# Products of field pairs: the second input tile loaded by one transfer of 1 MB instead of four of 256 KB

## The chip, the cores and the metric

The kernel runs on the 8 cores of one Trainium2 chip, each with an eighth of the batch and nothing exchanged between them. The metric is the device time of the slowest core in microseconds, the median of three runs: 200.47 us, the runs lying between 200.16 and 201.32 us.

## The reference

The input is 2048 rows, each seen as 32 fields by 64 numbers. For each row the product of every pair of the 64 numbers is formed, field by field, and the pairs p < q are kept:

```
x   = inputs.reshape(-1, 32, 64)
xt  = transpose(x, (0, 2, 1))                 # batch, 64, 32
had = einsum('bhd,bmd->bhmd', xt, xt)         # batch, 64, 64, 32
had = had.reshape(B, 32, 64, 64)
y   = had[:, :, iu, ju].reshape(B, -1)        # iu, ju = triu_indices(64, k=1)
```

There are 2016 products of float32 for each of 32 fields, so the output (66 MB on each core) is some thirty times the input (2.1 MB on each core). Each output is one multiplication.

## The kernel before

**Tiling.** A core has 256 rows of the batch, in two tiles of 128, one row to a partition. A tile's input is 2048 float32 on each partition (8 KB), 1 MB in all. The 64 numbers of a field group are split into two halves of 32 (a and b). A tile's work is eight units in this order: four units of the "square" (half a by half b, 4 MB each), two of "triangle0" (pairs within half a, 3968 KB each) and two of "triangle1" (pairs within half b). So there are 16 units, each written to one of five buffers in turn (`BUFFERS`, `products0` to `products4`).

**VectorE** (the block `dve`, lines 117 to 149) computes the units one after the other, with one multiplication (line 130) for each step of a unit. Before the first unit of the second tile it waits for every load of that tile (lines 135 to 137). From the sixth unit on it waits before each unit until all stores of the buffer's last unit have landed (line 140). Within the very first unit it waits at each step for those loads of tile 0 that the step needs (lines 145 to 147).

**SyncE** (`sp`, lines 151 to 165) issues two of tile 0's loads first (`SP_LOADS`: loads 0 and 2, of 128 and 256 KB), and then all stores in the order of the pieces: it waits until piece k is computed (line 160) and issues its store (line 161). The first four units are cut into pieces (`FIRST_STORES`): unit 0 is cut into four pieces of 256 KB (the fields of its first step one pair at a time) and six of 512 KB, later units into fewer and larger ones, and all from unit 4 on are one store each. At the very end it waits for all stores.

**ScalarE** (`act`, lines 107 to 115) computes nothing. It issues loads 1 and 3 of tile 0 (128 and 512 KB, `ACT_FIRST_LOADS`), and then the loads of tile 1, each behind a wait on `piece_computed` (line 114): load 4 behind the first piece, load 5 behind the second, 6 behind the third, 7 behind the fourth (`ACT_LATER_LOADS`). These are the same events that release the first four stores on SyncE.

`LOADS` gives each load as (tile, first row group, last row group), 256 bytes to a row group on each partition. The host lays the input out load by load (in `kernel`, the loop over `LOADS` that fills `rows_of`), so that a load's rows lie one behind the other in memory, and each partition receives one contiguous row: 1 KB in loads 0 and 1, 2 KB in load 2, 4 KB in load 3, and 2 KB in loads 4 to 7.

What the loads of ScalarE and the transfers of SyncE share is the set of 16 DMA engines: SyncE's transfers show in the profile as queue q1, ScalarE's as queue q10.

Of the kernel before, what the change touches and what calls it, by code (L numbers as in the profile page):

```python
# [21 lines left out]
BUFFERS = 5  # L22


LOADS = ((0, 0, 4), (0, 4, 8), (0, 8, 16), (0, 16, 32), (1, 0, 8), (1, 8, 16), (1, 16, 24), (1, 24, 32))
SP_LOADS = (0, 2)
ACT_FIRST_LOADS = (1, 3)
ACT_LATER_LOADS = ((1, 4), (2, 5), (3, 6), (4, 7))


FIRST_STORES = (
# [32 lines left out]
def build(nc: bass.Bass, x_dram: bass.AP, out_drams: dict):  # L64
    TILES, X = x_dram.shape[0], x_dram.shape[1] // P
    F, halves, D = max(j1 for _, _, j1 in LOADS), 2, 32
    ROW = halves * D
# [26 lines left out]
    with ExitStack() as ctx:  # L94
        x = ctx.enter_context(nc.sbuf_tensor("x", [P, TILES * X], F32))
        products = [ctx.enter_context(nc.sbuf_tensor(f"products{b}", [P, UNIT], F32)) for b in range(BUFFERS)]
        rows_loaded = [ctx.enter_context(nc.semaphore(f"rows_loaded{n}")) for n in range(len(LOADS))]
        piece_computed = ctx.enter_context(nc.semaphore("piece_computed"))
# [3 lines left out]
        def load(engine, n):  # L102
            t, j0, j1 = LOADS[n]
            rows = bass.AP(x_dram.tensor, (t * X + j0 * ROW) * P, [[(j1 - j0) * ROW, P], [1, (j1 - j0) * ROW]])
            engine.dma_start(x[:, t * X + j0 * ROW:t * X + j1 * ROW], rows).then_inc(rows_loaded[n], 16)  # L105

        @block.scalar
        def _(act):

            for n in ACT_FIRST_LOADS:  # L110
                load(act, n)
            for pieces, n in ACT_LATER_LOADS:

# [4 lines left out]
        def _(dve):  # L118
# [13 lines left out]
            for u, (t, part, _) in enumerate(units):  # L132
                if t > 0 and units[u - 1][0] < t:

                    for n, (loaded_tile, _, _) in enumerate(LOADS):
                        if loaded_tile == t:
# [4 lines left out]
                for _, _, piece_steps, skipped, fields in pieces_of(u):  # L141
                    for n in piece_steps:
                        if u == 0 and skipped == 0:

                            for m, (loaded_tile, j0, _) in enumerate(LOADS):
                                if loaded_tile == 0 and n * BAND <= j0 < (n + 1) * BAND:
# [68 lines left out]
```

How the kernel before makes its waits and increments, by code:

```python
        @block.scalar  # L107
        def _(act):
            for n in ACT_FIRST_LOADS:
                load(act, n)
            for pieces, n in ACT_LATER_LOADS:
                act.wait_ge(piece_computed, pieces)
                load(act, n)
# [1 line left out]
        @block.vector  # L117
# [9 lines left out]
                              [[TILES * X, P], [0, fields], [dj * ROW + dd, count], [1, columns]])  # L127
                out = bass.AP(products[u % BUFFERS], starts[part][n] + skipped * count * columns,
                              [[UNIT, P], [count * columns, fields], [columns, count], [1, columns]])
                return nc.vector.tensor_tensor(out, in0, in1, MULT)
            for u, (t, part, _) in enumerate(units):
                if t > 0 and units[u - 1][0] < t:
                    for n, (loaded_tile, _, _) in enumerate(LOADS):
                        if loaded_tile == t:
                            dve.wait_ge(rows_loaded[n], 16)
                if u >= BUFFERS:
                    dve.wait_ge(piece_stored[u % BUFFERS], 16 * stores_from(u % BUFFERS, u))
# [1 line left out]
                    for n in piece_steps:  # L142
                        if u == 0 and skipped == 0:
                            for m, (loaded_tile, j0, _) in enumerate(LOADS):
                                if loaded_tile == 0 and n * BAND <= j0 < (n + 1) * BAND:
                                    dve.wait_ge(rows_loaded[m], 16)
                        last = multiply(u, n, skipped, fields)
                    last.then_inc(piece_computed, 1)
```

## Time and profile before

| what | us |
|---|---|
| median of three runs | 200.47 |
| the profiled execution, its own time | 200.32 |
| its span, slowest core (7) | 198.5 |
| spans of the eight cores | 196.8 to 198.5 |
| VectorE busy on core 7 | 144.7 |
| mean rate of the DMA engines over the span | 343 GB/s |

The span runs from the first to the last instruction of a core; the execution's own time holds 1.8 us more, which lie around the span. VectorE is the only engine that computes. It begins at 4.2 us and ends at 150.5 us; what follows is the draining of the stores. In the profile a "packet" is one record of a DMA engine, and the page counts 6337 of them, of which 704 are under 512 bytes: 16 for each of the 44 transfers. The page's rows of bytes per slice are GB/s, moved by all 16 DMA engines of the core together. The share of DMA in a stretch is the time of all records in it over 16 times the stretch; records of one engine can overlap a little, so that it reads up to 1.06.

### The profile page before, as it was taken

The page shows a single profiled execution, that of the slowest core. Times are in us where ns is not written, and L with a number is a line of the kernel's source. Part 1 is how long each engine was busy: PE and PEld are TensorE (multiplying, and loading weights), DVE is VectorE, ACT ScalarE, POOL GpSimd, SP SyncE. Part 2 cuts the span into 40 slices and gives each one's busy share as a digit, 9 for nine tenths or more (in the row PEclk, how much of TensorE's full clock was granted, in tenths as well). Part 3 has the DMA queues.
Part 4 walks back from the last instruction along what each step waited for, and adds up shares of the span by engine and source line. Part 5 has one row for each costly group of instructions (what it writes and reads, how often), then busy time and mean ns, then how long its engine had stood idle before and what let it go on. Part 6 is the DMA issues. An engine that isn't in the chain of part 4 may idle for free.

```text
span 198.5 us, 199 instructions; the slowest of 8 cores (196.8 to 198.5 us)
## 1 busy us (share of the span) xinstructions
DVE 144.7 (73%) x122; POOL 0.2 (0%) x4
## 2 busy tenths in 40 slices
DVE  1999999999999999999999999999793000000000
POOL 0000000000000000000000000000000000000000
DMA  5999999999999999999999999999999999999994
GB/s 126 295 383 365 343 347 357 358 350 358 355 379 358 352 358 358 320 371 333 377 342 350 370 337 356 370 343 350 363 343 355 358 352 358 345 358 333 371 339 198
DMA packets 6337, 68.17 MB, mean 343 GB/s; under 512 B 704, under 2 KB 960, under 8 KB 4032
## 3 DMA queue, kind: packets, MB, share of 16 engines
q1 hardware_dynamic: 5472, 66.46, 95.7%
q10 hardware_dynamic: 864, 1.70, 2.9%
q14 instruction: 1, 0.01, 0.0%
HBM read 2.10 MB, written 66.06 MB: 343 GB/s over the span
## 4 chain that ended last, share of the span: by engine, by line
DVE 53%; DMA 22%; DVEq 1%; SPq 0%; issue 0%
DVE products L130 53%; DMA square_dram<-products 19%; DMA x<-x_dram 3%; DVEq L94 1%; SPq L105 0%; DVEq L140 0%
## 5 line engine op out<-in xcount | busy, mean ns | idle before, releaser
L130 DVE TENSOR_TENSOR products<-x 128x256 f32<-128x256 f32 (+4 forms) x122 | 144.7, 1263 | 5.8 <-DMA x<-x_dram 4.5
L195 POOL MEMSET const-bfloat16-1.0<- 128x1 bf16 x1 | 0.1, 101 | 0.0
L195 POOL MEMSET const-uint8-127<- 128x1 uint8 x1 | 0.1, 101 | 0.0
L195 POOL MEMSET const-float32-0.0<- 128x1 f32 x1 | 0.1, 98 | 0.2 <-issue 0.2
L195 POOL MEMSET const-float32-1.0<- 128x1 f32 x1 | 0.1, 98 | 0.0
## 6 DMA issues: line engine op xcount, KB each, us to landing
triangle_dram<-products SPq DMA_DIRECT2D x8, 3968.0 KB, 35.5
square_dram<-products SPq DMA_DIRECT2D x4, 4096.0 KB, 36.0
square_dram<-products SPq DMA_DIRECT2D x14, 512.0 KB, 9.7
square_dram<-products SPq DMA_DIRECT2D x4, 1024.0 KB, 14.1
square_dram<-products SPq DMA_DIRECT2D x2, 2048.0 KB, 17.5
square_dram<-products SPq DMA_DIRECT2D x4, 256.0 KB, 6.0
x<-x_dram ACTq DMA_DIRECT2D x4, 256.0 KB, 6.5
x<-x_dram ACTq DMA_DIRECT2D x1, 512.0 KB, 6.7
```

Of the source, the lines that this page charges most:

```text
L94: with ExitStack() as ctx:
L130: return nc.vector.tensor_tensor(out, in0, in1, MULT)
L195: nc = bacc.Bacc("TRN2", target_bir_lowering=False, num_devices=CORES)
```

## The change

Loads 4 to 7 become one load, load 4, of all 32 row groups of tile 1. ScalarE issues it behind the first piece, and its three later waits and loads are gone. As the host lays out the input by `LOADS`, each partition's row of the load is contiguous, 8 KB long. The semaphores `rows_loaded` go from eight to five, and VectorE's waits before the second tile from four to one. Nothing else in the kernel differs.

```diff
-LOADS = ((0, 0, 4), (0, 4, 8), (0, 8, 16), (0, 16, 32), (1, 0, 8), (1, 8, 16), (1, 16, 24), (1, 24, 32))
+LOADS = ((0, 0, 4), (0, 4, 8), (0, 8, 16), (0, 16, 32), (1, 0, 32))
 SP_LOADS = (0, 2)
 ACT_FIRST_LOADS = (1, 3)
-ACT_LATER_LOADS = ((1, 4), (2, 5), (3, 6), (4, 7))
+ACT_LATER_LOADS = ((1, 4),)
```

## Rows read from the trace of the kernel before

**Rows 1.** The page: busy time, the busy tenths, and GB/s in 40 slices.

```profile
DVE 144.7 (73%) x122; POOL 0.2 (0%) x4
DVE  1999999999999999999999999999793000000000
...
DMA  5999999999999999999999999999999999999994
GB/s 126 295 383 365 343 347 357 358 350 358 355 379 358 352 358 358 320 371 333 377 342 350 370 337 356 370 343 350 363 343 355 358 352 358 345 358 333 371 339 198
```

**Rows 2.** Stretches of core 7: length, busy of each engine, PE clock, DMA share, GB/s.

```profile
4.00:8.00 4.00, 3.51 (x5) 0.00 (x0) 1.00 0.96 265
8.00:12.00 4.00, 4.00 (x5) 0.00 (x0) 1.00 1.01 332
12.00:16.00 4.00, 4.00 (x4) 0.00 (x0) 1.00 1.04 412
16.00:20.00 4.00, 4.00 (x5) 0.00 (x0) 1.00 1.03 356
...
40.00:100.00 60.00, 60.00 (x52) 0.00 (x0) 1.00 1.01 354
...
150.00:190.00 40.00, 0.54 (x1) 0.00 (x0) 1.00 1.00 352
```

**Rows 3.** The last store, issued at 150.6: KB, us to landing.

```profile
triangle_dram<-products SPq DMA_DIRECT2D x1, 3968.0 KB, 47.6
```

**Rows 4.** The chain of waits: start us, us, what.

```profile
1.16 5.80 DMA x<-x_dram
...
67.33 0.05 DVEq L140
```

**Rows 5.** VectorE's waits: us in total, times, longest us.

```profile
DVE products L130 <- DMA x<-x_dram: 4.5, 2, 4.2
DVE products L130 <- DMA square_dram<-products: 1.3, 1, 1.3
```

**Rows 6.** The beginning in order of time: start us, us, what.

```profile
4.93 0.35 SPq L161 DMA_DIRECT2D square_dram<-products  x1
4.94 0.36 ACTq L105 DMA_DIRECT2D x<-x_dram  x1
...
6.98 13.71 DVE L130 TENSOR_TENSOR products<-x 128x1024 f32<-128x1024 f32 x12 [0.27 <-DMA x<-x_dram]
```

**Rows 7.** Loads 3, 4 and 7, issued at 1.1, 4.94 and 6.7: KB, us to landing.

```profile
x<-x_dram ACTq DMA_DIRECT2D x1, 512.0 KB, 6.7
...
x<-x_dram ACTq DMA_DIRECT2D x1, 256.0 KB, 5.3
...
x<-x_dram ACTq DMA_DIRECT2D x1, 256.0 KB, 7.9
```

**Rows 8.** Core 7, 8 to 12 us, by queue: packets, MB, share of 16 engines.

```profile
q1 hardware_dynamic: 373, 0.68, 51.7%
q10 hardware_dynamic: 364, 0.65, 49.0%
```

**Rows 9.** Core 5, 8 to 12 us, ScalarE's queue (2 KB rows).

```profile
q10 hardware_dynamic: 420, 0.77, 50.6%
```

**Rows 10.** 14 to 16 us, 4 KB stores alone: core 7, then core 5.

```profile
q1 hardware_dynamic: 228, 0.82, 104.1%
...
q1 hardware_dynamic: 228, 0.82, 100.9%
```

**Rows 11.** Stretches of core 0, then of core 5, columns as in rows 2.

```profile
4.00:8.00 4.00, 2.78 (x5) 0.00 (x0) 1.00 0.98 244
8.00:12.00 4.00, 4.00 (x4) 0.00 (x0) 1.00 1.06 382
...
16.00:20.00 4.00, 4.00 (x4) 0.00 (x0) 1.00 1.02 356
...
8.00:12.00 4.00, 4.00 (x5) 0.00 (x0) 1.00 1.06 405
```

## The prediction

> **What bounds the kernel now.** I read the page first. VectorE is busy for 144.7 us and is done well before the end, while the DMA engines are busy in nine tenths or more of every slice but the first and the last [rows 1]. The chain of waits names VectorE for half of the span, but that is the path that releases the last store. What counts is what lies in front of that store: issued at 150.6 us it lands 47.6 us later [rows 3], and its own 4.06 MB would need only 11 us at 356 GB/s. So some 36 us of older stores are queued before it, and VectorE could be many microseconds later without moving the end. VectorE waits for a store once, for 1.3 us, and for loads 4.5 us in all [rows 5].
>
> The stretches then tell how the bytes flow. There are four phases [rows 2]. Up to 8 us the engines are filling: 265 GB/s from 4 to 8 us. From 8 to 12 us core 7 moves 332 GB/s, at a full share of 1.01. From 12 to 16 us it moves 412. From 16 us to the end it moves 352 to 356, at a full share too, whatever the size of the stores. The last phase holds over nine tenths of the bytes. The bytes are fixed, so the time is the total of four phases at the rate of each, and only a change of a rate, or an engine left without work, can change it.
>
> **The change part by part.**
>
> *Issue and waits on ScalarE.* Three waits and three issues of about 0.36 us [rows 6] go. ScalarE computes nothing, nobody waits for it but the loads, and SyncE issues its stores at the same time as before (4.93 against 4.94 for the load, each on its own sequencer). Worth 0; no cover is needed.
>
> *VectorE's wait before tile 1.* Four waits become one, on its line before 67.33 us [rows 4]. The four loads have long landed there: the last is issued at 6.7 and lands 7.9 us later, at 14.6 [rows 7]. The waits are passed in a few hundredths of a microsecond, in an engine with some 36 us of backlog behind it. Worth 0. For the new load to matter here it would have to land 52 us later than the old ones.
>
> *Tile 0's loads in front of it.* The new load is issued at 4.94, as load 4 was, on the queue that still holds load 3, which lands at 1.1 + 6.7 = 7.8 us. Load 2 is on the other queue; it is issued at 1.16 and takes 5.80 us, to 6.96 [rows 4], and VectorE's second step starts at 6.98 behind it [rows 6]. Where an engine has finished its part of load 3 early, it now takes a row of 8 KB where it took one of 2 KB, before it returns to load 2 or to the first store. If every one of load 2's last two rows met such a row, that is 2 times 6 KB at about 39 us per MB (below), or 0.5 us more for load 2. It is hidden: from 6.98 VectorE makes a 512 KB piece in 13.71 / 12 = 1.14 us [rows 6], or 459 GB/s, faster than any phase drains, and at that time the engines hold 1 MB of load and 1 MB of first pieces, which take them 2.1 / 0.39 = 5.4 us. Only a delay of VectorE of more than about 5 us would leave them idle. Bounds 0 and 0.5 us of VectorE, 0 at the end.
>
> *The load itself.* The same 1.05 MB now comes in 128 rows of 8 KB instead of 512 of 2 KB. This is the only term. What a MB costs an engine is the share times 16 times the stretch, over the MB:
> - 2 KB rows of loads, core 7, 8 to 12 us: 0.490 x 64 / 0.65 = 48 us per MB [rows 8].
> - the same on core 5: 0.506 x 64 / 0.77 = 42.1 [rows 9].
> - 4 KB rows of stores alone, 14 to 16 us: 1.041 x 32 / 0.82 = 40.6 on core 7 and 1.009 x 32 / 0.82 = 39.4 on core 5 [rows 10].
>
> No row shows 8 KB rows while the engines are the limit. Going from 2 to 4 KB takes off 2.7 on core 5, so an overhead for each row that halves again would take off another 1.3 or so: 38, an estimate. For the load that gives 1.05 x (42.1 - 38) / 16 = 0.27 us with core 5's figures, and with core 7's (48 to about 39) 1.05 x 9 / 16 = 0.6 us. Core 7's 48 holds slow reads, whose number need not fall with the rows. I take 0.3, near the undisturbed row.
>
> *Does that arrive at the end?* The rate falls from 412 to 356 at about 16 us while the row size stays 4 KB [rows 2], so something beyond the engines is the limit from there. If what it allows depends on time, bytes moved earlier are bytes gained, and the 0.3 us arrives whole. If it is a store of credit in bytes, the gain only brings the fall forward and 0 arrives. Bounds 0 and 0.6; I keep 0.3, since core 7, with 332 GB/s from 8 to 12 us, and core 0, with 382, are both at 356 from 16 to 20 us [rows 2, 11]: the one that had moved less got no longer fast phase.
>
> The Trainium skill ("HBM Reference", section "Specifications (TRN2)") gives about 358 GB/s as what one core gets when both cores of a memory stack stream. The 352 to 356 of this trace from 16 us on agree, the 412 from 12 to 16 us do not. Were the rule in force from the start, the load's gain would be 0 and the time 200.5.
>
> *Order between the queues.* From 8 to 12 us the two queues moved 373 and 364 records [rows 8], so the engines take them in turn, a row of each. With 8 KB rows against 2 KB the load takes about four fifths of the bytes and lands after about 1.31 / 0.39 = 3.4 us, at 11 to 12 us instead of 14.6; the first four stores land later than before, up to about 13 or 14 us. Their buffer is wanted again only by the sixth unit, tens of microseconds later. Worth 0.
>
> **The sum.** 200.32 (the profiled execution) - 0.3 = 200.0; span 198.2. That execution lay 0.15 under the median of 200.47, so the forecast of the median is 200.2.
>
> **The rivals.**
>
> *No gain at the end.* The credit case: 200.5, within 0.5% as well. For it speaks the sharp fall at 16 us on a full share; against it, what the term above says.
>
> *Faster: each load has a cost of its own on the engines, and the small rows cause the slow records.* The stretch 8 to 12 us of core 7 lacks 4 x (1 - 332 / 412) = 0.8 us against the next one, and the half of the stretch before it in which the loads can have been there lacks 2 x (1 - 265 / 412) = 0.7. If all of this came from the four loads and went with them, the gain would be 1.5 us: 199.0. Against it: core 5 moves 405 GB/s with the same loads [rows 11], and 14 to 16 us is full with 512 KB stores one behind the other [rows 10], so a transfer of its own does not empty the engines. The time is also set by the slowest core. The Trainium skill ("DMA: Bandwidth & Descriptors", section "Bandwidth") has the rule to batch transfers to at least 1 MiB, and its fit of 2.0 us plus the bytes at 436 GB/s (section on the anatomy of one DMA) would make 10.4 us of the four loads and 4.4 of the one, 6 us saved and 194.5, were the transfers one after the other. The trace disagrees on this: loads issued 0.6 us apart are in flight together, each 5.3 to 7.9 us to landing.
>
> *Slower: reads in a bunch are slow.* The stretches that are nearly all loads are the slowest: 244 GB/s on core 0 from 4 to 8 us at a share of 0.98 [rows 11], 265 on core 7. Today's loads are mixed half and half with stores in the stretch that follows. The new one makes about 7 to 11 us four fifths reads, on all eight cores at once. If its 1.31 MB (with the stores between) went at 244 GB/s instead of 382 (core 0 from 8 to 12), that is 5.4 us instead of 3.4: 2 us later, 202.4, for the store stream behind would be pushed back whole. It decides from 1.31 / (3.4 + 1.0) = 298 GB/s downward. For it: a full share at 244 means slow records, not missing work. Against it: the slow time is also when the very first reads run, and the rates rise at about 8 us on all cores while reads are still half.
>
> *The change doesn't do what it says*: an 8 KB row could be carried as several records. Stores of 31 KB rows count one record a row, so I give it no weight; it would be 200.5.
>
> **How the numbers follow.** About 0.5%, 1.0 us here, is what a measurement can tell from no change, so faster means under 199.5, slower over 201.5. Forecast 0.62, at 200.2 with its own range of 199.8 to 200.6; no gain 0.13, at 200.5; the faster rival 0.11, at 199.0, nearly all of it under the bound; the slower one 0.14, at 202.4, of which 0.12 is over the bound. So 0.12 faster, 0.76 same, 0.12 slower. The range: 199.4 to 201.4 holds the first two with the scatter of the runs (0.7 us down to 0.9 up around the middle) and leaves most of both outer rivals outside.
>
> **What would show it.** In the changed kernel: ScalarE's load of 1 MB lands 6 to 8 us after 4.94; from 8 to 12 us its queue moves most of the bytes in few records, and its cost per MB is near 38 to 40 (the term is right) or near 42 to 48 (no gain). The mean of core 7 from 8 to 12 us is near 400. VectorE's second step starts between 6.9 and 7.5, the rate from 16 us on is again 352 to 356, and the last store is again some 47 us in flight. Slower is right if 8 to 12 us shows under 300 GB/s at a full share; the faster rival, if 4 to 8 us rises above 300. The forecast is wrong if the rate of the last phase changes by more than 0.5%: it has nine tenths of the bytes, and nothing in my sum touches it.

## The result: slower by 0.33%, where a small gain was forecast

In runs of both kernels side by side the kernel after took 201.27 us (median of 19 runs, 200.90 to 202.09) and the kernel before 200.66 us (19 runs). The ratio is 1.0033 with a 95% interval of 1.0020 to 1.0047: 0.4 to 0.9 us slower. The forecast was 200.2 us where the kernel before took 200.47, a gain of 0.3 us.

The page of the kernel after, slowest core 4: span, GB/s in 40 slices, and ScalarE's queue (records, MB, share of 16 engines).

```profile
span 199.3 us, 195 instructions; the slowest of 8 cores (198.2 to 199.3 us)
...
GB/s 104 252 392 358 352 349 355 357 352 357 357 382 357 344 369 338 363 350 363 338 366 335 355 368 348 368 335 362 348 348 360 338 363 344 363 338 376 338 357 178
...
q10 hardware_dynamic: 432, 1.70, 3.2%
```

The same line of the page of the kernel before:

```profile
q10 hardware_dynamic: 864, 1.70, 2.9%
```

The same bytes, the same busy VectorE (144.8 us), and ScalarE's queue has half its records, 432. But its 1.70 MB now take 3.2% of the engines instead of 2.9%: fewer rows, and more time for them. The second slice fell from 295 to 252 GB/s [rows 1].

The stretches of core 4 of the kernel after (length, VectorE, GpSimd, PE clock, DMA share, GB/s).

```profile
4.00:8.00 4.00, 2.50 (x4) 0.00 (x0) 1.00 0.93 233
8.00:12.00 4.00, 3.92 (x4) 0.00 (x0) 1.00 0.97 304
12.00:16.00 4.00, 4.00 (x4) 0.00 (x0) 1.00 1.04 403
16.00:20.00 4.00, 4.00 (x5) 0.00 (x0) 1.00 1.03 346
40.00:100.00 60.00, 60.00 (x51) 0.00 (x0) 1.00 1.02 357
150.00:190.00 40.00, 1.64 (x5) 0.00 (x0) 1.00 1.00 352
```

The loss lies before 20 us; the long phase behind it is as it was [rows 2]. The slowest core of one execution is not the best comparison, so I take the mean over the eight cores' rows, in stretches of 2 us:

```
GB/s, mean of 8 cores    6-8   8-10  10-12  12-14  14-16  16-18
before                   307    379    368    420    407    376
after                    295    293    368    413    394    351
```

From 8 to 10 us the kernel after moves 86 GB/s less, which is 0.17 MB; over 6 to 18 us it is 0.29 MB, and at 354 GB/s that is 0.8 us. The measured loss is 0.4 to 0.9 us. These rates come from one execution of each kernel. The two queues from 8 to 10 us (records, MB, share of 16 engines), core 0 of the kernel before, then of the kernel after:

```profile
q10 hardware_dynamic: 210, 0.39, 53.3%
q1 hardware_dynamic: 220, 0.40, 51.4%
...
q10 hardware_dynamic: 71, 0.58, 89.0%
q1 hardware_dynamic: 69, 0.12, 15.8%
```

Record for record the queues are nearly equal in both, but after the change 71 rows of the load carry 0.58 MB and 69 of the stores 0.12. As the mean of the cores' rows of this stretch, the loads went from 178 to 238 GB/s and the stores from 202 to 55.

### The profile page after: what moved, and what is told of

It reads as the page before. It is cut to its first block, busy times and chain, and to the rows that moved or that the text cites. A ratio compares the mean times of both kernels' runs of the same rounds, so it can differ in the third digit from the quotient of the medians.

```text
span 199.3 us, 195 instructions; the slowest of 8 cores (198.2 to 199.3 us)
## 1 busy us (share of the span) xinstructions
DVE 144.8 (73%) x122; POOL 0.2 (0%) x4
## 4 chain that ended last, share of the span: by engine, by line
DVE 52%; DMA 22%; DVEq 1%; issue 0%; SPq 0%
DVE products L130 52%; DMA square_dram<-products 19%; DMA x<-x_dram 3%; DVEq L94 1%; SPq L105 0%
## 5 line engine op out<-in xcount | busy, mean ns | idle before, releaser
L130 DVE TENSOR_TENSOR products<-x 128x256 f32<-128x256 f32 (+4 forms) x122 | 144.8, 1267 | 6.9 <-DMA x<-x_dram 5.6
```

The lines of the kernel that those rows point to most:

```text
L130: return nc.vector.tensor_tensor(out, in0, in1, MULT)
```

## The experiments

Each ran beside the kernel before on the same chip, so that each ratio is its own comparison. "8 to 10 us" is always the mean over the eight cores of one profiled execution. My first theory (A) was that row size sets the share of reads: the engines take a row of each queue in turn, and a stretch with most of its bytes read is slow. The rivals were that too much load is outstanding at once, whatever its rows (B), and that one transfer stands for four (C). A ratio compares medians of many executions, the GB/s come from one, and that one can lie off its kernel's median: the one of e15_4k_rows_again took 201.13 us against 200.62, that of e11_first_load_early 202.51 against 201.41.

### Four runs: time of release, row size, number of transfers

**Four loads at once.** In the kernel before:

```diff
-ACT_LATER_LOADS = ((1, 4), (2, 5), (3, 6), (4, 7))
+ACT_LATER_LOADS = ((1, 4), (1, 5), (1, 6), (1, 7))
```

> The kernel before, with all four 256 KB loads of tile 1 (2 KB rows) issued behind the first piece instead of behind pieces one to four. Theory A (row size sets the share of reads: the engines take a row of each queue in turn, so an 8 KB load row against a 2 KB store row makes 7 to 11 us four fifths reads, and reads are slow there): rows are 2 KB, turns are equal, so ratio 1.000, within 0.999 to 1.001, and 8 to 10 us at about 380 GB/s averaged over the cores. Theory B (too much load outstanding too early, whatever its rows): ratio 1.003, 8 to 10 us near 290 GB/s. Theory C (it matters that one transfer replaces four): 1.000.

Ratio 1.0013 (0.9988 to 1.0038), 8 to 10 us at 339 GB/s: between before (379) and after (293). The time can't tell it from before; the rate lies between the theories. In the two stretches behind it, 10 to 14 us, it had 404 and 421 GB/s (before 368 and 420), so that by 20 us it was level with the kernel before.

**The 8 KB load behind the fourth piece.** In the kernel after:

```diff
-ACT_LATER_LOADS = ((1, 4),)
+ACT_LATER_LOADS = ((4, 4),)
```

> The kernel after, with its one load of 1 MB in 8 KB rows issued behind the fourth piece (about 6.7 us) instead of the first. Theory A: the share of reads is again four fifths, but from about 8 us, when records of 8 KB have nearly stopped being slow in the profile after (538 ns mean from 8 to 9 us, 361 from 10 to 11): ratio between 1.000 and 1.0025, the load lands at 12 to 13 us. Theory B: ratio 1.000 at most, as the load is released later than most of the old ones. Theory C (one transfer against four): 1.003. If reads are slow by their own share whatever the time, records of 8 KB are slow here from 8 to 10 us too, and the ratio is 1.003.

Ratio 1.0075 (1.0048 to 1.0102). Worse than all three expected. 8 to 14 us ran at 219, 261 and 341 GB/s. So it is not the early start that costs.

**One transfer with 2 KB rows.** In the kernel after, with tile 1 laid out in memory in four blocks:

```diff
+            if t == 1:
+                rows = bass.AP(x_dram.tensor, t * X * P, [[8 * ROW, P], [8 * ROW * P, 4], [1, 8 * ROW]])
+                to = bass.AP(x, t * X, [[TILES * X, P], [8 * ROW, 4], [1, 8 * ROW]])
+                engine.dma_start(to, rows).then_inc(rows_loaded[n], 16)
+                return
...
-    for t, j0, j1 in LOADS:
+    for t, j0, j1 in LOADS[:4] + tuple((1, j, j + 8) for j in range(0, 32, 8)):
```

> One transfer of 1 MB behind the first piece as in the kernel after, but its memory laid out in four blocks as before, so that each of its 512 rows has 2 KB. Theory A: ratio 1.000, within 0.999 to 1.001, queue records of ScalarE near 84 to 95 ns a row. Theory B: 1.003. Theory C: 1.003.

Ratio 1.0042 (1.0024 to 1.0060), 8 to 10 us at 240 GB/s. This speaks against A: small rows, and as slow as the kernel after. It speaks for C too: four transfers of the same rows, released at the same moment, had 339 GB/s and 1.0013, though the intervals of the two ratios overlap.

**Four transfers of 8 KB rows, 32 partitions each, behind pieces one to four.** In the kernel after:

```diff
-ACT_LATER_LOADS = ((1, 4),)
+ACT_LATER_LOADS = ((1, 4), (2, 5), (3, 6), (4, 7))
...
+            if n >= 4:
+                p0 = 32 * (n - 4)
+                rows = bass.AP(x_dram.tensor, X * P + p0 * X, [[X, 32], [1, X]])
+                engine.dma_start(x[p0:p0 + 32, X:2 * X], rows).then_inc(rows_loaded[n], 16)
+                return
...
```

> Four loads of 256 KB behind pieces one to four as before, but each of 32 partitions with rows of 8 KB. Theory A: ratio 1.003, 8 to 10 us near 290 to 300 GB/s, 8 KB records of 450 to 550 ns there. Theory B: 1.000. Theory C: 1.000.

Ratio 1.0069 (1.0036 to 1.0101), but not in the way of A: 8 to 10 us ran at 351, and 10 to 14 us at 334 and 360 where before had 368 and 420. From 10 to 12 us it was the stores' rows that took longer, 55 us of engine time per MB against 41 in the kernel after; the load's took 49. A had 290 to 300 GB/s, B and C no loss, so none of them fits. The run changes which partitions a transfer covers together with its rows, so it doesn't settle the question of row size.

### Four runs: place in memory, and later release

**Released behind the sixteenth piece**, in the kernel after:

```diff
-ACT_LATER_LOADS = ((1, 4),)
+ACT_LATER_LOADS = ((16, 4),)
```

> The kernel after, with its one load of 8 KB rows issued behind the sixteenth piece, at about 20.7 us, where stores have 4 KB and soon 8 KB rows and the rate is 350 to 356 GB/s. Theory A (a stretch that is mostly reads is slow; the row sizes set the share): reads are half or two thirds of the bytes, the stretch while the load is in flight falls to 280 to 330 GB/s for 4 us, ratio about 1.001 to 1.003. Theory D (what is slow is the start: up to 12 us): no stretch falls, ratio 0.998 to 1.001. Theory F (a transfer with much data on the second queue holds back the stores' own descriptors wherever it stands): a stretch under 300 GB/s, ratio 1.003 or more.

Ratio 1.0080 (1.0064 to 1.0096). It was issued at 20.7 us and took 11.9 us to land, and from 24 to 26 us the cores moved 184 GB/s. Theories A and D fall here; F had a stretch under 300 GB/s and 1.003 or more. The run on the stores' own queue, below, shows that a second queue isn't needed for it.

**Rows 9 KB apart in memory.** In the kernel after:

```diff
+PAD = 256
...
+            if t == 1:
+                rows = bass.AP(x_dram.tensor, (X + PAD) * P, [[X + PAD, P], [1, X]])
...
```

> The kernel after, with tile 1 laid out in memory with 9 KB from row to row instead of 8 KB; the load reads the same 8 KB rows. Theory E (rows a power of two apart, read by 16 engines at once, meet in the memory): the 8 KB records fall from 470 to 540 ns (7 to 9 us) to near 309, ratio 0.999 to 1.001. Theories A, D and F: nothing changes, ratio 1.003, records of 450 to 550 ns.

Ratio 1.0025 (1.0011 to 1.0039), 8 to 10 us at 306. Still slow: at 9 KB, the one other distance tried, the rows cost nearly as much.

**The first tile's memory read again.** In the kernel after:

```diff
+            if t == 1:
+                rows = bass.AP(x_dram.tensor, 0, [[X, P], [1, X]])
```

> The kernel after, except that the load of the second tile reads the first tile's memory again (8 KB rows, same place in SBUF, same time), so the second tile's products are those of the first tile's values. Theory G (memory is slow at its first reading, and one load that opens all of it at once pays that on all engines together): 8 KB records near 309 ns from 7 us on, ratio 0.998 to 1.001. Theories A, E and F: as the kernel after, ratio 1.003, records of 450 to 550 ns from 7 to 9 us.

Ratio 1.0059 (1.0038 to 1.0081), 8 to 10 us at 296. (The second tile's products are those of the first tile's values.) Memory read a few microseconds earlier is no quicker: it is not the first reading.

**Four 2 KB loads behind pieces 13 to 16.** In the kernel before:

```diff
-ACT_LATER_LOADS = ((1, 4), (2, 5), (3, 6), (4, 7))
+ACT_LATER_LOADS = ((13, 4), (14, 5), (15, 6), (16, 7))
```

> The kernel before, with its four loads of 256 KB (2 KB rows) issued behind pieces 13 to 16 (17.3 to 20.7 us) instead of 1 to 4. If the loads cost only their bytes wherever they stand, 8 to 12 us rises to 400 GB/s and more and the stretch from 19 us on gives it back: ratio 0.998 to 1.001. If the early phase has room that stores alone can't use, or the other way round, it is 1.002 or 0.997.

Ratio 1.0051 (1.0032 to 1.0069). The stretch from 8 to 10 us didn't rise (367), but those beside it did: from 6 to 8 us 367 GB/s instead of 307, from 10 to 12 us 404 instead of 368. By 12 us the cores had moved 0.24 MB more than before. The late loads took back more than that: 18 to 22 us ran at 260 and 218 GB/s. The ratio is above both expectations.

### Four runs: share of reads, and VectorE

**The load on the stores' own queue**, behind the first store. In the kernel after:

```diff
-ACT_LATER_LOADS = ((1, 4),)
+ACT_LATER_LOADS = ()
...
+                    if computed == 1:
+                        load(sp, 4)
```

> The kernel after, but SyncE issues the load of 1 MB (8 KB rows) on the stores' own queue, right behind the first store; ScalarE has no later load. Theory A (in the profile after, ScalarE's reads got 215 to 250 GB/s from 7 to 10 us and the stores only one 2 KB row for each 8 KB row; the larger the share of reads before about 10 us, the lower the sum): now there is a stretch of some 4 us that is nearly all reads, at 250 to 290 GB/s in all, and the ratio is 1.004 to 1.008, above the 1.003 of the kernel after. Theory H (what costs is that two queues are served in turn while one holds long rows): the load passes at the engines' rate, 8 KB records near 309 ns, ratio 0.999 to 1.001.

Ratio 1.0081 (1.0060 to 1.0102). 8 to 10 us at 225, 10 to 12 us at 296. Theory H falls; A had this rate nearly, and 1.004 to 1.008. On core 2, from 8 to 10 us, the stores' queue holds nothing but the load:

```profile
q1 hardware_dynamic: 52, 0.43, 105.2%
```

All engines are busy, and reads alone move 213 GB/s: 1.052 x 32 / 0.43 = 78 us of engine time per MB, against 40.6 for 4 KB stores [rows 10].

**Two loads of 4 KB rows, behind pieces one and three.** In the kernel before:

```diff
-LOADS = (..., (1, 0, 8), (1, 8, 16), (1, 16, 24), (1, 24, 32))
+LOADS = (..., (1, 0, 16), (1, 16, 32))
-ACT_LATER_LOADS = ((1, 4), (2, 5), (3, 6), (4, 7))
+ACT_LATER_LOADS = ((1, 4), (3, 5))
```

> Two loads of 512 KB with 4 KB rows behind pieces one and three. Theory A: reads are two thirds of the bytes while they run, at up to 250 GB/s, so 330 to 375 GB/s in all from 8 to 10 us averaged over the cores; ratio 1.000 to 1.002, between before and after. Theory H: between too, ratio 1.001 to 1.002. If it equals before (0.999 to 1.001) with 8 to 10 us at 375, only 8 KB rows cost.

Ratio 0.9977 (0.9963 to 0.9990), 8 to 10 us at 384. Faster, which none had expected; it was run twice more (below).

**VectorE late.** In the kernel before the second step also waits for load 3:

```diff
-                                if loaded_tile == 0 and n * BAND <= j0 < (n + 1) * BAND:
+                                if loaded_tile == 0 and (n * BAND <= j0 < (n + 1) * BAND or (n == 1 and m == 3)):
```

> The kernel before, except that VectorE's second step also waits for load 3, which lands about 0.9 us after load 2; so VectorE is later by some 0.9 us from there on, more than it was in the kernel after (0.6 us on the mean of the cores), and nothing else changes. If VectorE's lateness is hidden, as the prediction had it: ratio 0.999 to 1.001. Theory V (the kernel after is slower because VectorE begins its second step later): ratio 1.003 to 1.005.

Ratio 0.9999 (0.9987 to 1.0011). In its profile the second step of core 7 starts (start us, us, what):

```profile
9.89 10.31 DVE L130 TENSOR_TENSOR products<-x 128x1024 f32<-128x1024 f32 x9 [2.90 <-DMA x<-x_dram]
```

That is the latest core, 2.9 us after its 6.98 [rows 6]. On the mean of the cores the second step starts at 8.4 us, against 7.1 before and 7.8 in the kernel after, and it costs nothing. VectorE's later second step in the kernel after is not the cause. In this profile the cores had moved 0.2 MB less than before by 20 us, 0.6 us at 354 GB/s, and the time shows none of it: the bytes missing in one execution give a loss to about half a microsecond only.

**Load 4 without a wait.** In the kernel before:

```diff
-ACT_FIRST_LOADS = (1, 3)
-ACT_LATER_LOADS = ((1, 4), (2, 5), (3, 6), (4, 7))
+ACT_FIRST_LOADS = (1, 3, 4)
+ACT_LATER_LOADS = ((1, 5), (2, 6), (3, 7))
```

> The kernel before, with load 4 (256 KB, 2 KB rows) issued without a wait behind load 3, at about 1.6 us, loads 5 to 7 behind pieces 1 to 3. The engines move only 174 GB/s from 4 to 6 us on the mean of the cores and lack work there between tile 0's loads and the first store. Theory A: reads are slow then anyhow and this load slips in between; at best 0.25 MB more by 8 us, 0.6 us: ratio 0.997 to 1.000. Against it: load 2 is held back and VectorE's second step with it, which costs nothing if e6 shows it hidden; if it isn't, ratio 1.000 to 1.003.

Ratio 1.0019 (1.0002 to 1.0036), 8 to 10 us at 316 in the one execution profiled, the slowest of its twelve. No gain from filling the start with more reads.

### Four runs: rows against transfers, cleanly

**One transfer with 4 KB rows**, behind the first piece: as the one with 2 KB rows, in two blocks.

```diff
+                rows = bass.AP(x_dram.tensor, t * X * P, [[16 * ROW, P], [16 * ROW * P, 2], [1, 16 * ROW]])
+                to = bass.AP(x, t * X, [[TILES * X, P], [16 * ROW, 2], [1, 16 * ROW]])
...
```

> One transfer of 1 MB behind the first piece, its memory laid out in two blocks, so that each of its 256 rows has 4 KB. Theory A (share of reads before 10 us, by the rows): 2 to 1 against the 2 KB store rows, 8 to 10 us at 360 to 380 GB/s, ratio 0.998 to 1.001. Theory J (it is that one transfer brings all rows at once, which also left the stores' queue empty in the run with one transfer of 2 KB rows): ratio 1.003 to 1.004, 8 to 10 us under 320 GB/s, the stores' queue under one row for each row of the load.

Ratio 1.0047 (1.0029 to 1.0065), 8 to 10 us at 238. Theory A falls; J (what counts is that one transfer brings all its rows at once) has the rate and the empty stores' queue, and the ratio is a little above its 1.004. The queues of core 4 from 8 to 10 us:

```profile
q10 hardware_dynamic: 128, 0.52, 100.8%
q1 hardware_dynamic: 6, 0.01, 0.9%
```

128 records of the load beside 6 of the stores (0 to 41 on the eight cores). Yet all first stores were issued by then; on core 5, two of them, the first and the fourth, issued from 4.8 us on (KB, us to landing):

```profile
square_dram<-products SPq DMA_DIRECT2D x1, 256.0 KB, 6.3
...
square_dram<-products SPq DMA_DIRECT2D x1, 256.0 KB, 8.6
```

The first store lands in 6.3 us, the fourth takes 8.6. In the kernel before, the same two of core 5 took 4.6 and 6.7.

**Two loads of 4 KB rows, both behind the first piece**: `ACT_LATER_LOADS = ((1, 4), (1, 5))`.

> Two loads of 512 KB with 4 KB rows, both behind the first piece. Theory A: as with pieces one and three, ratio 0.997 to 1.000. Theory J: between that and one transfer, ratio 1.000 to 1.002.

Ratio 1.0018 (1.0005 to 1.0031), 8 to 10 us at 310: as J has it, and its only difference from the pair behind pieces one and three (0.9977) is that the second load doesn't wait for the third piece.

**The staged pair again**, the kernel of e7_4k_rows_twice.

> The same kernel as e7_4k_rows_twice, once more. If the gain is real: ratio 0.9965 to 0.999; if it was chance: 0.999 to 1.001.

Ratio 0.9991 (0.9980 to 1.0002), 8 to 10 us at 395. Core 4 from 8 to 10 us:

```profile
q10 hardware_dynamic: 125, 0.45, 57.9%
q1 hardware_dynamic: 171, 0.32, 41.1%
```

The same rows as in the run with one transfer of 4 KB rows, nearly the same 0.45 and 0.52 MB of load, but 0.32 MB of stores beside it instead of 0.01. The same 4 KB rows of the load took 0.579 x 32 / 0.45 = 41 us of engine time per MB here and 1.008 x 32 / 0.52 = 62 there. So the size of a row doesn't set its price; how the load is let in does.

**The late load on the stores' queue**: as above, with `if computed == 16`.

> SyncE issues the load of 1 MB with 8 KB rows on the stores' own queue behind the sixteenth store, at about 20.7 us; ScalarE has no later load. If the hole of the late loads (stores at half rate for 5 us before the first record of the load) comes from waking the idle second queue: no such hole, ratio under 1.004. If it comes from reads among the backlog of stores: the reads stand some 12 us behind in the queue, a stretch of 3 to 6 us near 200 to 250 GB/s follows between 30 and 40 us, ratio 1.005 to 1.009.

Ratio 1.0098 (1.0079 to 1.0117). The stretches of core 2:

```profile
20.00:22.00 2.00, 2.00 (x3) 0.00 (x0) 1.00 1.03 358
24.00:26.00 2.00, 2.00 (x2) 0.00 (x0) 1.00 1.11 186
26.00:28.00 2.00, 2.00 (x2) 0.00 (x0) 1.00 0.96 168
28.00:30.00 2.00, 2.00 (x2) 0.00 (x0) 1.00 1.07 203
32.00:34.00 2.00, 2.00 (x2) 0.00 (x0) 1.00 0.98 406
```

The hole is there with no second queue to wake, so it belongs to reads issued among stores. But it came from 24 to 30 us and not, as expected, behind 30 us when the reads' own turn comes, and the ratio is above the range.

### Two last runs

**More spread than before**: `ACT_LATER_LOADS = ((1, 4), (3, 5), (5, 6), (6, 7))` in the kernel before.

> The kernel before, with its four loads of 256 KB (2 KB rows) behind pieces 1, 3, 5 and 6 (4.9, 6.1, 8.2 and 9.4 us) instead of 1 to 4. If the amount of load released at once is all that counts, less at a time is as good or better: 0.998 to 1.000. If a load released from about 8 us on costs more, as with the loads behind pieces 13 to 16 (1.0051): 1.001 to 1.004.

Ratio 1.0014 (0.9998 to 1.0029): no gain. 8 to 10 us ran at 400, but 10 to 14 us at 308 and 314, where before had 368 and 420. The loads released from about 8 us on take back what the first stretch won.

**The staged pair, third time.**

> The same kernel as e7_4k_rows_twice, a third time. A real gain of some 0.15%: ratio 0.997 to 0.9995. No gain: 0.9995 to 1.001.

Ratio 1.0003 (0.9987 to 1.0018). With 0.9977 and 0.9991 that is 0.9990 on the mean. The three don't agree on a gain, so I don't claim one: two staged loads of 4 KB rows are as good as four of 2 KB, perhaps 0.1% better.

### What the runs say together

```
load of tile 1                         8-10 us, GB/s            load,      MB behind   ratio
                                       all / loads / stores     us per MB  by 20 us
one transfer, 4 KB rows (e13)          238 / 223 / 15           68         0.34        1.0047
one transfer, 2 KB rows (e3)           240 / 223 / 17           60         0.26        1.0042
one transfer, 8 KB rows (after)        293 / 238 / 55           57         0.30        1.0033
two of 4 KB rows at once (e14)         310 / 244 / 67           54         0.24        1.0018
four of 2 KB rows at once (e1)         339 / 201 / 139          50         0.02        1.0013
four of 2 KB rows, one a piece         379 / 178 / 202          45         0           1
two of 4 KB rows, behind 1 and 3 (e15) 395 / 203 / 190          41         0.08        0.9991
```

Loads and stores are the cores' means of the queues' MB over 2 us, with load 3's last rows in them. "us per MB" is what a MB of the loads cost the engines in that stretch; for the stores it was 41 to 43 in all seven. In these seven, reads never come at more than 244 GB/s from 8 to 10 us, while stores alone reach over 400 a few microseconds later. One transfer, or two at once, raise the reads by 45 to 66 GB/s and take 135 to 187 GB/s from the stores. In these seven kernels the time follows the rate of the stretch and the price of the load. It doesn't in all: the four transfers of 32 partitions had 351 GB/s there and 1.0069, and lost their bytes later.

Two things of the change count, and the pairs in the table part them. The same rows released at once instead of by portions cost more (e14 beside e15, on the same chip: 201.12 and 200.62 us). And the same rows released at the same moment cost more as one transfer than as several (e3 beside e1: 201.49 and 200.78 us, 240 and 339 GB/s; e13 beside e14: 201.76 and 201.12 us, 238 and 310 GB/s). So theory C is part of it. Row size has no such order: 2, 4 and 8 KB in one transfer all cost 0.3 to 0.5%, with intervals that overlap.

What stays open is why reads are dear when they are released together or in one transfer, and why the stores get so little beside one large transfer. With 8 KB rows the two queues had as many records (71 and 69). The Trainium skill ("DMA: Bandwidth & Descriptors", section "Queues, rings and completion order") says that each engine goes round the queues that have work and takes a whole packet from one before it switches; this trace agrees in that both queues got equal turns, and doesn't show the packets. With one transfer of 4 KB rows there were 128 rows to 6, where equal turns would have given 128 to 128. So the rows of the later stores were not there to be taken, or not taken; the records don't tell which. Untested is also whether reads are dear because all eight cores read at the same time: in every run they did.

## Why the prediction was wrong, step by step

- *Where the time is decided.* Right: the long phase from 20 us on is at 352 to 357 GB/s in both kernels, and the loss lies before it.
- *Issue and waits on ScalarE, VectorE's wait before tile 1.* Right as far as seen: no wait of VectorE but those on tile 0's loads and the one of 1.3 us on a store.
- *Load 2 held back by up to 0.5 us, hidden.* Hidden, yes; the size was a little over the bound. It took 5.2 to 6.7 us before (mean of the cores 5.95) and 5.2 to 7.6 after (6.56), 0.6 more. On core 4 the second step starts at 8.08, where I gave 6.9 to 7.5. That this is free is shown by the run in which VectorE was later still, at no cost.
- *The load itself.* This is the step that failed. I priced the load's rows by an overhead that halves with their size, 42 to 38 us of engine time per MB, and took 0.3 us as gain. On core 4 from 8 to 12 us, 0.85 MB of it took 72.9% of 16 engines:

```profile
q10 hardware_dynamic: 120, 0.85, 72.9%
q1 hardware_dynamic: 195, 0.36, 23.6%
```

  That is 0.729 x 64 / 0.85 = 55 us per MB, not 38; over the eight cores it was 47 to 55, 51 on the mean, against 42 to 48, 45 on the mean, before. The price of a row was taken from stretches in which reads and stores were mixed half and half, and it doesn't hold where the load has the engines mostly to itself. The high price ended at about 10 us: on the mean of the cores the load cost 57 us per MB from 8 to 10 us and 40 from 10 to 12. In the run behind piece 16 its rows cost 38 from 30 to 32 us, the price that I had estimated. The term was to be a gain of 0.3 us; the bytes missing by 18 us make it a loss of some 0.8. That 201.27 lies within the range of 199.4 to 201.4 is owed to the range's width; the time moved the other way.
- *Bounds.* I gave this term 0 and 0.6, both on the side of a gain. The rows I had for mostly reads, 244 and 265 GB/s from 4 to 8 us [rows 2, 11], belonged into its bounds and stood only in a rival.
- *Does it arrive at the end.* I kept the view that it does, and the deficit of 0.29 MB, 0.8 us, fits the 0.4 to 0.9 us measured. The run with VectorE late, whose 0.2 MB didn't arrive, warns that this is one execution's count.
- *Order between the queues.* As many rows of each as forecast, and the load landed at 11.2 to 12.9 us on the eight cores (forecast 11 to 12). I called it worth 0 because nobody waits for the first stores. Nobody does; but it made the stretch mostly reads. The higher price of the load came with that, and I had set the two queues' order at 0 without asking for it.
- *The slower rival, "reads in a bunch are slow".* This is what happened, at a third of its price. It had four fifths reads; the queues show 238 of 293. It put the rate at 244 GB/s for 5.4 us and the deciding point at 298; on the mean of the cores 8 to 10 us had 293, but 10 to 12 us was already at 368, as before. So the slow stretch was less than half as long, and 2 us became some 0.6. I gave it 0.14. My signs would not have told it: 8 to 12 us had 304 GB/s on core 4, neither near 400 nor under 300.
- *The faster rival*, a cost of its own for each transfer. Wrong in sign: at equal rows and equal release, one transfer had the lower rate both times. The Trainium skill's advice to batch transfers to 1 MiB and more ("DMA: Bandwidth & Descriptors", section "Bandwidth") would favour the change; here one transfer of 1 MB is 0.33% slower than four of 256 KB. The page measured it, as it did the fit that I set beside this rival, on transfers issued from GpSimd; these come from ScalarE, among stores.

## What to carry to other kernels

Where stores set the time, as here, a load that nobody needs soon did best when it was let in by portions beside them, from the moment the engines had work, and neither in one transfer nor late. Price a mix of reads and stores from a stretch with that mix, and put the slow rows into the bounds of the term itself. An engine with a backlog behind it can be late for nothing, here VectorE by 1.2 us on the mean of the cores: ask what the DMA engines do meanwhile.

## What the runs showed of the hardware that was not expected

- *A late load costs more.* Issued from about 7 us on, the megabyte cost 0.5 to 1.0% instead of 0.3: 1.0075 behind piece 4, 1.0051 (2 KB rows) and 1.0080 behind pieces 13 to 16, 1.0098 on the stores' queue. In the last, on core 2, the stores fall to half their rate for six microseconds, 186, 168 and 203 GB/s at a full share; most of the load's rows pass only from 30 to 34 us, at 334 and 406. The missing bytes, 6 x (0.358 - 0.186) = 1.0 MB, are as many as the load has. Part of them comes back: by 40 us the cores are 0.75 MB behind the kernel before on the mean, which is 2.1 us at 354 GB/s; measured were 2.0. In the run behind piece 16 on ScalarE's queue the dip of 24 to 26 us is the same 184 GB/s, and there the queues can be told apart. Core 2, 24 to 26 us, holds nothing but stores:

```profile
q1 hardware_dynamic: 103, 0.39, 102.6%
```

  The engines are busy all the time, and a MB of stores costs them 1.026 x 32 / 0.39 = 84 us instead of some 40. Why stores slow down before a record of the load is seen isn't settled.
- *Reads alone are slow up to 10 us*: 213 GB/s with all engines busy. Beside the few stores of the kernel after, rows 9 KB apart and a second reading of the same memory left the loads at 248 and 238 GB/s, against 238.
